# Mixture-of-experts block of a gated cross-attention layer: the scatter clears leave the expert stage, and two shared blocks' down products move among the pairs

### What does this kernel compute?

```python
x = x + tanh(g_xattn) * attention(layernorm(x), ctx, mask)     # 4096 tokens of 256
h = layernorm(x)
topk_idx, topk_w = router(h)                # 6 of 32 experts for each token
h_e = square(relu(einsum('th,eih->tei', h, up_w))) * combine   # 128 hidden per expert
moe = einsum('tei,ehi->th', h_e, down_w)
shared = square(relu(h @ shared_up.T)) @ shared_down.T         # 512 hidden
x = x + tanh(g_ffn) * (moe + shared)
...
```

### Which lines change?

The clear behind each pair of output scatters is gone; the clears behind the row scatters stay. The down products of shared blocks 3 and 4 leave the stretch ahead of the pairs and become eight products of one token tile among the pairs; with blocks 5 to 7 that makes 28 products where 20 were, behind every third or fourth pair from pair 1 on. Block 3's hidden values stay in `h_odd` until then, so the saved transposes of pairs 0 to 5 take other buffers, and those from pair 6 on the buffer `att`, behind a wait for the row scatters that read it. Down products of block 2 come earlier, between the ranks and the counts, and `add_shared(1, 0)` ahead of `router_slots(7)`.

```diff
-GAP = 5
+GAP, FULL = 5, 3
-EARLY, EARLY_PAIRS = 8, 8
+EARLY, EARLY_PAIRS, XT_EARLY = 8, 8, 6
-SHARED_STEP = {2 + 5 * i: i for i in range(8 * (NBLK - GAP) - TB)}
+LATE = [(i, s) for i in range(FULL, NBLK) for s in range(8) if i >= GAP or s >= 4][:-TB]
+SHARED_STEP = {1 + 27 * k // 7: task for k, task in enumerate(LATE)}
...
         def xt(p):
-            return (xt_early if p < EARLY_PAIRS else xt_late)[:, p % 2, :]
+            return xt_early[p % 2] if p < XT_EARLY else xt_late[:, p % 2, :]
...
                         bounds_check=bound, oob_is_err=False).then_inc(s_ys[p % 8], 16)
-                pause()
...
             def save_rows_t(p):
                 act.wait_ge(s_step, ROWS_T + p)
+                if p == XT_EARLY:
+                    act.wait_ge(s_sca[1], 16 * 24 * 3)
...
             router_select(7)
+            add_shared(1, 0)
             router_slots(7)
             router_weights(7)
-            add_shared(1, 0)
             add_shared(1, 1)
...
-            for i in range(2, GAP):
-                add_shared(i, 0)
-                add_shared(i, 1)
+            add_shared(2, 0)
+            add_shared(2, 1)
...
             down(1, 1)
+            down(2, 0)
             pe.wait_ge(s_slot, NBLK)
...
-            up(3, 0)
-            up(3, 1)
+            down(2, 1)
             pe.wait_ge(s_til, 1)
...
-            up(3, 2)
-            up(3, 3)
+            up(3, 0)
+            up(3, 1)
...
             ins.then_inc(s_tab, 1)
+            up(3, 2)
+            up(3, 3)
             for s in range(4):
                 up(4, s)
-            for i in range(2, GAP):
-                down(i, 0)
-                down(i, 1)
             pe.wait_ge(s_row, 1)
```

More of the change, by code:

```diff
@@ L140, in flamingo_block @@
         prob_t = att[:, 2 * NCH * P:3 * NCH * P]
-        xt_early = h_odd[:, 0:2, :]
         xt_late = att[:, 0:1024].rearrange("p (r n) -> p r n", r=2)
@@ L169, in flamingo_block @@
         relu = [hot[:, :, :, :].rearrange("p t k e -> p (t k e)")[:, 0:256], x_n1[:, 0, :]]
+        xt_early = [picked[:, :, :, :].rearrange("p t k e -> p (t k e)")[:, 0:512],
+                    hot[:, :, :, :].rearrange("p t k e -> p (t k e)")[:, 256:768]]
         y_sb = [hid_0[:, i * 512:(i + 1) * 512] for i in range(4)] + [
@@ L542, in hidden_late @@
                 act.wait_ge(s_up, 4 * i + s + 1)
[L543 to L546, removed]
+                if s == 0:
+                    act.wait_ge(s_dn2, 4 * (i - FULL))
                 h = h_late[:, s, :]
@@ L634, in load_parts @@
                 if t == 0:
-                    act.wait_ge(s_dn, 2 * GAP)
+                    act.wait_ge(s_dn2, 4)
                 if t >= 3:
@@ L648, in _ @@
                     save_out(p - 2)
-                if p in SHARED_STEP and SHARED_STEP[p] % 8 < 4:
-                    hidden_late(GAP + SHARED_STEP[p] // 8, SHARED_STEP[p] % 8)
+                if p in SHARED_STEP and SHARED_STEP[p][1] < 4:
+                    hidden_late(*SHARED_STEP[p])
                 if p in PART_LOAD:
@@ L802, in add_late @@
             def add_late(t):
-                dve.wait_ge(s_dn2, t - TB * GAP + 1)
+                dve.wait_ge(s_dn2, t - TB * FULL + 1)
                 V.scalar_tensor_tensor(x_all[:, t, :], ps[:, 5, t % 2 * D:(t % 2 + 1) * D], tanh_g[:, 1:2], x_all[:, t, :],
@@ L1034, in _ @@
                     pick_rows(p // 2)
-                if p in SHARED_STEP and SHARED_STEP[p] % 8 >= 4:
-                    add_late(TB * (GAP + SHARED_STEP[p] // 8) + SHARED_STEP[p] % 4)
+                if p in SHARED_STEP and SHARED_STEP[p][1] >= 4:
+                    add_late(TB * SHARED_STEP[p][0] + SHARED_STEP[p][1] - 4)
                 for step in (2, 1, 0):
@@ L1268, in down_late @@
                     pe.wait_ge(s_h, t + TB)
-                if t > TB * GAP:
-                    pe.wait_ge(s_acc2, t - TB * GAP)
+                if t > TB * FULL:
+                    pe.wait_ge(s_acc2, t - TB * FULL)
+                h = h_odd if t // TB == FULL else h_late
                 for s in range(4):
-                    ins = M(ps[:, 5, t % 2 * D:(t % 2 + 1) * D], h_late[:, s, t % TB * P:(t % TB + 1) * P], down_sh[:, s, :],
+                    ins = M(ps[:, 5, t % 2 * D:(t % 2 + 1) * D], h[:, s, t % TB * P:(t % TB + 1) * P], down_sh[:, s, :],
                             start=s == 0, stop=s == 3, skip_group_check=True)
@@ L1386, in expert_down @@
                 if p < 2:
-                    pe.wait_ge(s_acc, 2 * GAP - 1 + p)
+                    pe.wait_ge(s_acc, 2 * FULL - 1 + p)
                 else:
@@ L1407, in _ @@
                 if p in SHARED_STEP:
-                    i, s = GAP + SHARED_STEP[p] // 8, SHARED_STEP[p] % 8
+                    i, s = SHARED_STEP[p]
                     if s < 4:
```

### What did one profiled run look like?

How to read it: one execution, slowest core, us unless ns; L and a number is a source line. 1 busy time by engine, 2 the same in 40 slices (tenths; PEclk the granted TensorE clock), 3 DMA queues, 4 the chain that set the end, 5 groups by cost and what they waited for, 6 DMA issues and landing times.

```text
span 784.1 us, 17916 instructions
## 1 busy us (share of the span) xinstructions
PE 713.5 (91%) x5420; PEld 603.3 (77%) x5420; DVE 515.6 (66%) x1744; ACT 441.4 (56%) x1331; POOL 587.8 (75%) x781
## 2 busy tenths in 40 slices
PE   5979899999999999989989999999999999988877
PEld 4868788788888888865747788899888888767755
DVE  0765667787878787865461355565678888785773
ACT  1266566686868686835322466665666465646520
POOL 1246244888888888888888578888888888888883
PEclk9999999999999999999989999999999999998988
DMA  8900000252222222525558366665799999988764
GB/s 301 351 19 3 1 3 16 89 191 93 81 96 81 90 86 89 196 88 207 191 200 281 111 204 196 195 186 176 225 314 336 320 318 335 320 290 297 245 210 141
DMA packets 77662, 140.54 MB, mean 179 GB/s; under 512 B 13686, under 2 KB 60033, under 8 KB 77056
## 3 DMA queue, kind: packets, MB, share of 16 engines
q1 hardware_dynamic: 50896, 63.26, 26.0%
q0 software_dynamic: 19968, 52.34, 18.1%
q10 hardware_dynamic: 6704, 23.80, 9.3%
HBM read 73.80 MB, written 69.73 MB: 183 GB/s over the span
## 4 chain that ended last, share of the span: by engine, by line
PE 35%; POOL 30%; DVE 13%; issue 9%; DVEq 5%; ACT 4%; DMA 3%; ACTq 1%; POOLq 0%; SPq 0%
POOL token_parts L453 25%; PE ps L1178 5%; PE ps L1242 5%; POOL bias_o L424 5%; PE ps L1254 4%; PE ps L1189 4%; PE ps L1079 4%; PE ps L1165 2%; PE ps L1129 2%; DVE nmax L729 2%; ACT att L509 2%; PE ps L1377 2%; DMA picked<-in_mask 1%; PE ps L1392 1%; DVEq L744 1%
## 5 line engine op out<-in xcount | busy, mean ns | idle before, releaser
L430 POOL DMA_INDIRECT routed_rows<-x_n,slots x120 | 123.6, 1030 | 29.9 <-issue 19.2
L453 POOL DMA_INDIRECT token_parts<-hid,place x112 | 113.4, 1013 | 34.3 <-issue 25.9
L1392 PE MATMUL ps<-big,att 128*128 x448 | 120.4, 392 | 17.6 <-ACT hot L626 5.8
L602 ACT ACTIVATE att<-ps 128x512 f32<-128x512 f32 x104 | 62.1, 597 | 107.7 <-PE ps L1365 92.9
L424 POOL MEMSET bias_o<- 128x320 bf16 x304 | 119.0, 392 | 0.1
L1377 PEld LDWEIGHTS ps<-att 128*128 128x128 f32 x832 | 110.1, 193 | 5.5
L1377 PE MATMUL ps<-att 128*128 128x128 f32 x832 | 110.5, 276 | 0.0
L1392 PEld LDWEIGHTS ps<-big,att 128*128 128x128 f32 x448 | 78.3, 191 | 39.3 <-issue 33.0
L615 ACT ACTIVATE att<-big 128x256 f32 x224 | 80.2, 409 | 2.8 <-issue 2.1
L509 ACT ACTIVATE att<-ps,nmax 128x154 f32<-128x154 f32 x176 | 66.0, 407 | 19.2 <-DVE nmax L729 19.2
L1178 PE MATMUL ps<-att,big 128*64 128x128 f32 x1024 | 66.2, 280 | 6.9 <-DVE x_all L743 6.6
(11 more groups left out here) (245 smaller groups left out, 1484.2 us busy)
## 6 DMA issues: line engine op xcount, KB each, us to landing
mid<-routed_rows SPq DMA_DIRECT2D x224, 138.0 KB
big<-token_parts ACTq DMA_DIRECT2D x19, 768.0 KB
x_n<-token_parts ACTq DMA_DIRECT2D x9, 768.0 KB
routed_rows<-pad_row SPq DMA_DIRECT2D x1, 4416.0 KB, 21.9
routed_rows<-pad_row SPq DMA_DIRECT2D x32, 138.0 KB, 2.6
big<-in_x SPq DMA_DIRECT2D x4, 1024.0 KB, 16.2
big<-in_w_moe SPq DMA_DIRECT2D x2, 2048.0 KB, 9.2
big<-in_w_moe SPq DMA_DIRECT2D x1, 4096.0 KB, 14.3
```

The lines of the kernel that those rows point to most:

```text
L430: nc.gpsimd.indirect_dma_start(rows, bass.IndirectOffsetOnAxis(ap=slots[:, t, k:k + 1], axis=0), normed(t), None).then_inc(s_sca[t // TB % ...
L453: nc.gpsimd.indirect_dma_start(parts, bass.IndirectOffsetOnAxis(ap=place[:, p // 2 % 8, p % 2 * 2 + j:p % 2 * 2 + j + 1], axis=0), y_sb[p ...
L1392: ins = M(ps[:, 6 + p % 2, j * D:(j + 1) * D], h_t[:, p % 2, j * P:(j + 1) * P], w_exp[:, bass.ds(e, 1), 256:512].rearrange("p a n -> p (a ...
```

### What were the times without the change?

| | before |
|---|---|
| median of 3 runs | 787.61 us |
| the profiled execution: time / span | 786.28 / 784.1 us |
| busy share of the span: PE, DVE, ACT, POOL | 91%, 66%, 56%, 75% |
| `DMA_INDIRECT` to `token_parts` (L453) in the chain that ended last | 25% of the span |
| all clears (L424), both stages | 304, 119.0 us, mean 392 ns |
| first and last scatter of a row tile to the experts start (L430) | 133.2, 441.0 us |
| first and last scatter of an expert's output start (L453) | 449.9, 771.7 us |
| PE in one pair without a shared product, chain from 625.75 | down 0.86 + up 0.89 + transposes 0.44 us |
| DMA in 600 to 700 us | mean 327 GB/s |

### What happened to the run time?

Run time went down by 1.4%.

The changed kernel takes 775.62 us (median of 9 runs, 773.14 to 778.47), where the kernel before takes 786.83 (median of 10, 784.24 to 789.56): the ratio is 0.986, 95% interval 0.9835 to 0.988. It is 11 us faster. The profiled execution took 777.85 us, with a span of 775.8 where before had 784.1, so the two traces differ by 8.3 us of the 11. The medians and ratios here are of runs in the chip's faster state; one run of one experiment, in the slower one, is left out of them.

What follows compares the result with a forecast made beforehand. GpSimd's sequence was taken to bound the kernel from 453 us to the end. Gains of 11, 10, 2 and 2 us, together 25, with the 14 us tail unchanged, took 787.6 to 763 us; 8 in 10 between 747 and 778.

Steps and rivals of the forecast that it cites:

- GpSimd's sequence bounds the kernel: From 453 us to the end: two scatters, two gaps and a clear repeat, 2.82 us a pair, about 2.59 without the clear.
- The tail of 14 us behind the last scatter stays: End of the kernel, behind GpSimd's last scatter: 14 us before the change and, as forecast, unchanged after it.
- The start: Ahead of the pairs: two blocks' down products leave, 13.8 us; first output scatter moves from 453.4 to about 442, 11 us.
- Pairs 0 to 45: First 45 output pairs: each 0.22 us shorter without the clear, 10 us together.
- a floor of 2.62: TensorE's time a pair: 2.19 us of the pair's own work plus 0.43 for 28 shared products.
- Pairs 45 to 111: 56 pairs with parts loaded, at 2.75 to 2.8 us, gain 0.04 each, 2 us; the last 11 gain 0.2 each, 2 us.
- The slower side: Output scatters without clears back up in full DMA engines, every second taking 1.57 us; end near 827 us; chance slower 0.04.
- the predicted 25: Whole gain in us: 11 at the start, 10 for 45 pairs, 2 for 56 pairs, 2 for the last 11.

### Why was the prediction wrong?

The prediction was 763 us, 24.6 less than before; measured are 775.6, 11.2 less. The direction was right, the size was not.

- **The main cause.** The kernel had two chains of nearly the same length, and the prediction followed one. It said that from 453 us to the end GpSimd's sequence bounds the kernel, and that the 14 us behind the last scatter stay. GpSimd's side did shorten: the scatters of the last pair start at 754.8 us where they started at 770.4, 15.6 us earlier. TensorE and VectorE's side shortened by less: the relu of the last pair starts at 746.8 us where it started at 753.7, 6.9 us earlier. Behind it stand VectorE's last part additions and the last shared block's four down products, one after another with an addition between, until 766.3 us. Before, they ended at 772.6 us and GpSimd's last scatter at 772.7, so they did not show. After, they end 9 us behind it. The tail grows from 13.7 to 21.0 us. With the four products left out the changed kernel takes 768.97 us instead of 775.62; with the same four left out, the kernel before takes 787.1 against 786.75, no change. This is the failed step: "The tail of 14 us behind the last scatter stays". Two of the four run at half clock, 3.80 and 3.79 us at a granted clock of 0.50 where the fourth takes 1.99 at 1.00. By these figures half clock is an estimated 3.6 us of the tail; no run has the four at full clock.
- **The start.** Predicted were 11 us, from a first output scatter at 453.4 to one at 442. Measured are 4.7 us: the first starts at 449.9 us before and at 445.2 after. 453.4 was the first scatter in the chain of waits, and that is pair 1's; the timeline has pair 0's at 449.9. GpSimd was idle only 7.5 us there, between its last row scatter and the first output, so no more than that was to be had. The changed kernel's last row scatter started 2.7 us later (443.7 against 441.0 us), which took the rest; in the seven traces with the same row scatters it lies between 440.3 and 443.7.
- **Pairs 0 to 45.** Predicted were 0.22 us a pair, 10 us, from 2.82 us to a floor of 2.62, TensorE's own work with 28 shared products where there were 20 (those two figures differ by 0.20). Measured is 2.84 to 2.69, 6.7 us. The mechanism, that TensorE's work holds GpSimd above its own 2.6 us, is shown: with the eight moved products left out GpSimd's period falls to 2.58 us and the time from VectorE's relu of pair 0 to that of pair 45, which tells how far TensorE has come, is 8.7 us shorter. What was mis-sized is the floor. The relus already came every 2.62 us there before (444.1 to 562.0 us), and GpSimd fell from 5.8 to 15.6 us behind them. After, they come every 2.78 us. The relu of pair 0 starts 10.9 us earlier than before the change, that of pair 6 only 5.7 and that of pair 45 only 3.5. Two things took the lead back. One is a wait that the change added: the transposes of pair 6 are saved to `att` only when the last row scatter, which reads it, has landed. With 48 clears between the last row scatters left out, so that they end sooner, the relu of pair 6 comes 4.5 us earlier. The other is the moved products themselves: eight of 1.73 us, 13.8 us, left the stretch ahead of the pairs and came back between pairs 1 and 28.
- **Pairs 45 to 111.** Predicted were 2 us for the stretch in which parts are loaded, and 2 for the last pairs; measured are 2.1 and 2.2. The first came out by luck: the period there was 2.93 us before, where 2.82 was taken for the whole stage, and is 2.89 after, where 2.75 to 2.8 were expected. TensorE's floor is not what holds it there: the relus come every 2.88 us, and the chain runs through loads of rows of 8.3 to 9.6 us, with the DMA engines 95% busy.
- **The slower side.** The prediction's way to a slower kernel was that scatters with no clear between them back up, at 1.57 us for every second one. They do not: the 224 output scatters take 228.3 us after and 227.6 before, 1019 and 1016 ns on average.
- **The sum.** In the two traces 4.7 + 6.7 + 2.1 + 2.2 are, rounding apart, the 15.6 us to the last scatters; less 7.3 for the longer tail, 8.3 us, the difference of the two spans. Of the 16.7 us by which the predicted 25 miss that, 7.3 are the tail, 6.3 the start and 3.3 pairs 0 to 45. With the clears left out alone the kernel takes 779.5 us, with the products moved alone 780.17, against 787.18 before. The clears carry 7.7 us and the moves 7.0, but together 11.2. With the clears out the end is TensorE's side, and there the moves give only what TensorE keeps of its earlier start.

The Trainium skill has a rule for finding the limit, in "Perfetto Trace Analysis", Identifying the Most-Contended Engine: take the engine with the highest occupancy, and judge TensorE not by its matmuls' busy time but by how near its arithmetic comes to the peak and by its weight loads. The profile before gives 77% for weight loads and 75% for GpSimd. The trace agrees that this was close to a tie; the chain of waits, which named GpSimd for the end, shows only one of the two.

### What carries over to other kernels?

The chain of waits shows the chain that ended last, not the one that ended a little before it. Before pricing the removal of what it names, look for the last work of every other engine and for what has to follow it, and take as the gain the smaller of what the two chains give up. Moving work from ahead of a stage into the stage gains nothing on the engine that does it, if that engine is full there too: here 10.9 us of earlier start were 3.5 after 45 pairs. Look also at what a moved buffer has to wait for. Work that runs one product at a time behind other waits at the end of a kernel costs nothing while another chain is longer; here two such products took 3.80 and 3.79 us at half clock where 1.99 was their time at full clock. To read when a stage starts on an engine, take its first instruction from the timeline, not its first appearance in the chain.

### What did the runs show of the hardware that was not expected?

TensorE can stay at half clock through a row of short products with waits of 0.58 us between them. In the changed kernel it was two products (3.80 and 3.79 us at a granted clock of 0.50), and with the clears alone left out it was three (3.80, 3.80, 3.78). How long TensorE had been idle does not tell the clock by itself. Behind 2.73 us of idle time and four other matmuls, the first such product of the changed kernel took 1.89 us at 1.00; behind 2.68 us and four others, that of the kernel before took 3.49 us at 0.53.

With 48 of the clears between the last row scatters left out too, the outputs started 5.6 us earlier, and it gave nothing at the end of the kernel (777.19 us against 775.62). In its trace TensorE waited 11.3 us for loaded rows between pairs 45 and 100, where rows, parts and outputs are moved at once and where it waited 4.5 in the changed kernel, and these pairs took 11.7 us longer. That execution was some 6 us slower than the other three of its kernel. No run shows what made the loads slower.
